# Four attention layers and four feed-forward layers on one core: fewer instructions around the queries and maxima of the last attention, tiles of their own behind the experts, and another order on every engine

## What was changed

It does four things. The first scores of A3 contract over 64 rows instead of 32, and the two groups of a pass share one query tile: `qz` shrinks from four tiles to two, `q_sb` writes each with all 128 rows in one instruction and a column of ones and zeros (`side`) as scale, in A1 and in A3. The negated maxima of two groups are put beside each other in `mx3`, one transpose replaces two matmuls, and one addition replaces two copies. A2 and F3 get tiles of their own in the room of the loaded raw weights (`room`), and every part gets its own `stats`, `mv` and `rstd`; three waits on an earlier part go. `PLAN`, `LAG` and the tables of all engines are new. The tables are cut below; many more entries move.

```diff
-LAG = [3, 2, 3, 2, 2, 4, 4, 3, 4]
+LAG = [3, 2, 5, 2, 2, 4, 7, 5, 5]
...
-PLAN = (steps_of({F0: 4, A0: 0, A1: 8, ROUTE: 12})
+PLAN = (steps_of({F0: 4, A0: 0, A1: 6, ROUTE: 11})
...
-        + steps_of({A2: 0, F2: 6, A3: 10, F3: 14}))
+        + steps_of({A2: 0, F2: 3, A3: 8, F3: 13}))
...
-        qz = sb("qz", [P, 2, G, P])
+        qz = sb("qz", [P, 2, 2, P])
-        stats = [sb(f"stats{n}", [P, 2, STATS]) for n in range(2)]
+        stats = {n: sb(f"stats{n}", [P, 2, STATS]) for n in (A0, F0, A1, ROUTE, A2, F2, A3, F3)}
...
-        mx3 = sb("mx3", [P, G, QW])
+        mx3 = sb("mx3", [P, 2, P])
+        room = packed[3]
+        hid3 = room[:, 0:2 * F].rearrange("p (k n) -> p k n", k=2)
+        hid4 = room[:, 2 * F:4 * F].rearrange("p (k n) -> p k n", k=2)
+        xn2, xnT2, prob2, probT2, oT2 = (room[:, 4 * F + 2 * P * n:4 * F + 2 * P * n + 2 * P].rearrange("p (k n) -> p k n", k=2) for n in range(5))
...
             def q_sb(it, layer):
                 wait(act, layer, "q", it)
-                for g in range(G):
-                    rows = slice(QW * ROWS_OF[g], QW * ROWS_OF[g] + QW)
-                    kw = dict(bias=col["bq_3"][rows]) if layer == A3 else {}
-                    evac(qz[rows, it.k, g, :], bank[R_BANK[1]][rows, 0:P], layer, "q_sb", **kw)
+                for c in range(2):
+                    kw = dict(bias=col["bq_3"][:, c:c + 1]) if layer == A3 else {}
+                    evac(qz[:, it.k, c, :], bank[R_BANK[1]][:, 0:P], layer, "q_sb", scale=col["side"][:, c:c + 1], **kw)
...
                 for a in range(2):
-                    rows = slice(2 * QW * a, 2 * QW * a + 2 * QW) if layer == A1 else slice(QW * (2 * a + c), QW * (2 * a + c) + QW)
-                    pe.matmul(bank[S_BANK[a]][:, :].rearrange("p (h t) -> p h t", h=GH), qz[rows, it.k, 2 * c + a, :], kt[c if layer == A3 else 0][rows, it.b, :, :],
+                    rows = slice(2 * QW * a, 2 * QW * a + 2 * QW)
+                    pe.matmul(bank[S_BANK[a]][:, :].rearrange("p (h t) -> p h t", h=GH), qz[rows, it.k, c, :], kt[c if layer == A3 else 0][rows, it.b, :, :],
...
             def top_T(it, c):
                 wait(pe, A3, "max", it, 2 * c + 2)
                 claim(it, A3, f"m{c}")
-                for a in range(2):
-                    rows = slice(QW * (2 * a + 1 - c), QW * (2 * a + 1 - c) + QW)
-                    mm_ = pe.matmul(bank[S_BANK[0]][rows, 0:P], mx3[:, 2 * c + a, :], ident, start=True, stop=True)
-                mm_.then_inc(E[A3]["mt"].sem, 1)
+                pe.transpose(bank[S_BANK[0]][:, 0:P], mx3[:, c, :], ident).then_inc(E[A3]["mt"].sem, 1)
...
             def m_sb(it, c):
                 wait(dve, A3, "mt", it, c + 1)
-                for a in range(2):
-                    rows = slice(QW * (2 * a + 1 - c), QW * (2 * a + 1 - c) + QW)
-                    dve.tensor_copy(qz[rows, it.k, 2 * c + a, :], bank[S_BANK[0]][rows, 0:P]).then_inc(E[A3]["m_sb"].sem, 1)
+                dve.tensor_tensor(qz[:, it.k, c, :], qz[:, it.k, c, :], bank[S_BANK[0]][:, 0:P], ALU.add).then_inc(E[A3]["m_sb"].sem, 1)
...
 # TensorE's table for A3
-                    [(2, pv, A3, 0)],
-                    [(2, pv, A3, 1), (1, top_T, 0), (2, pv, A3, 2), None, (1, scores, A3, 1), None, (3, y, A3), None, None, (1, scoresT, 0)],
-                    [(0, xt, A3), None, None, (1, top_T, 1), (2, pv, A3, 3), None, None, (0, q, A3), (0, v, A3), None, None, (1, scoresT, 1), (0, scores, A3, 0)]],
+                    [(4, pv, A3, 0), None, None, (3, top_T, 0)],
+                    [(4, pv, A3, 1), None, (4, pv, A3, 2), None, None, None, (3, scores, A3, 1), (5, y, A3), None, (3, scoresT, 0)],
+                    [(2, xt, A3), None, None, (3, top_T, 1), (4, pv, A3, 3), (2, q, A3), (2, v, A3), None, (3, scoresT, 1), (2, scores, A3, 0)]],
...
 # GpSimd's tables for ROUTE and A2
-                    [(2, scatter), None, None, None, None, (0, rs, ROUTE)],
+                    [None, None, (1, rs, ROUTE)],
+                    [(2, scatter)],
...
-                    [(2, fetch_ahead), (2, rs, A2)]],
+                    [(3, rs, A2), (2, fetch_ahead)],
```

More of the change, by code:

```diff
@@ L40 @@
 SLOTS = 4
-PACK_FIRST = dict(ctxT=N, wkT_1=P, wkT_3=P, wvT_13=2 * P, ident=P, ones=P, causal=P, hmask=GH, hm3=2 * GH, one3=2 * GH, bk_3=2 * GH, bq_3=1, gates=8,
+PACK_FIRST = dict(ctxT=N, wkT_1=P, wkT_3=P, wvT_13=2 * P, ident=P, ones=P, causal=P, hmask=GH, hm3=2 * GH, one3=2 * GH, bk_3=2 * GH, side=2, bq_3=2, gates=8,
                   sumsel=P, x=N)
@@ L207, in build @@
         vz = sb("vz", [P, 2, VROW])
-        qz = sb("qz", [P, 2, G, P])
+        qz = sb("qz", [P, 2, 2, P])
         rsum = sb("rsum", [P, 2, P])
-        stats = [sb(f"stats{n}", [P, 2, STATS]) for n in range(2)]
-        mv = [sb(f"mv{n}", [P, 2, 2]) for n in range(2)]
+        stats = {n: sb(f"stats{n}", [P, 2, STATS]) for n in (A0, F0, A1, ROUTE, A2, F2, A3, F3)}
+        mv = {n: sb(f"mv{n}", [P, 2, 2]) for n in stats}
         stats_h = sb("stats_h", [P, 2, STATS])
         mv_h = sb("mv_h", [P, 2, 2])
-        rstd = [sb(f"rstd{n}", [P, 2, 4]) for n in range(2)]
+        rstd = {n: sb(f"rstd{n}", [P, 2, 2]) for n in stats}
         xn = [sb(f"xn{n}", [P, 2, P]) for n in range(2)]
@@ L313, in build @@
             F2: events(F2, **ffn, rs=3, up=1, gelu=1, hid=3, rs_hid=2),
-            A3: events(A3, **{n: c for n, c in att.items() if n != "probs"}, q=1, q_sb=G, v=1, v_sb=1, norm=2, mt=2, m_sb=4),
+            A3: events(A3, **{n: c for n, c in att.items() if n != "probs"}, q=1, q_sb=2, v=1, v_sb=1, norm=2, mt=2, m_sb=2),
             F3: events(F3, **ffn, rs=2, quant=7, up=1, relu=1, square=1, sumsq=1, rh=2, hq=7),
@@ L457, in rs @@
                 pool.wait_ge(ev.sem, ev.at(it, 2))
-                out = xn_all[:, it.b, :] if layer == ROUTE else xn[z][:, k, :]
-                pool.tensor_scalar(out, x_sb[:, it.b, :], mv[z][:, k, 0:1], rstd[z][:, k, 0:1], ALU.subtract, ALU.mult).then_inc(ev.sem, 1)
+                out = xn_all[:, it.b, :] if layer == ROUTE else (xn2 if layer == A2 else xn[SIDE[layer]])[:, k, :]
+                pool.tensor_scalar(out, x_sb[:, it.b, :], mv[layer][:, k, 0:1], rstd[layer][:, k, 0:1], ALU.subtract, ALU.mult).then_inc(ev.sem, 1)
             def norm0(it, g):
@@ L521, in _ @@
                     [],
-                    [],
-                    [],
-                    [(2, fetch_ahead), (2, rs, A2)]],
-                F2: [
-                    [None, (4, rs_hid)],
-                    [],
-                    [],
[L529 to L533, removed]
-                    []],
[L535 to L539, removed]
+                    [(3, rs, A2), (2, fetch_ahead)],
+                    [],
+                    []],
+                F2: [
+                    [(6, rs, F2)],
+                    [(7, rs_hid)],
+                    [],
+                    []],
+                A3: [
+                    [],
+                    [],
+                    [],
+                    [None, (4, rs, A3)]],
+                F3: [
+                    [(4, rs, F3)],
+                    [],
+                    [(5, rms_hid)],
+                    []],
             }
@@ L691, in attention @@
                 return [
[L692 to L695, removed]
+                    [None, None, None, (4, probsT_sb, layer, 2), (3, v_sb, layer), (3, exps, layer, 0), (4, probsT_sb, layer, 3)],
+                    [None, (3, exps, layer, 1)],
+                    [(3, probsT_sb, layer, 0), (2, xt_sb, layer)],
+                    [(3, exps, layer, 2), None, (3, probsT_sb, layer, 1), None, (3, exps, layer, 3), (2, q_sb, layer)]]
             stages = {
                 A0: [
[L699 to L702, removed]
+                    [None, None, (2, probsT_sb, A0, 2), (0, k_sb, 0), None, (1, exps, A0, 0), (0, k_sb, 1), (2, probsT_sb, A0, 3)],
+                    [None, (0, xt_sb, A0), (1, exps, A0, 1), None, (0, q_sb0, 0), (1, probsT_sb, A0, 0)],
+                    [None, None, None, (1, exps, A0, 2), (0, q_sb0, 1), (1, probsT_sb, A0, 1)],
+                    [None, (1, exps, A0, 3)]],
                 F0: [
@@ L711, in _ @@
                     [],
-                    [(0, xt_sb, ROUTE)],
+                    [(1, xt_sb, ROUTE)],
                     []],
@@ L724, in _ @@
                 F2: [
-                    [(1, xt_sb, F2)],
                     [],
-                    [(1, gelu2), (2, hT_sb2)],
+                    [(4, xt_sb, F2)],
+                    [(4, gelu2), (5, hT_sb2)],
                     []],
                 A3: [
+                    [None, None, None, None, (4, exps3, 3)],
                     [],
-                    [],
[L732 to L738, removed]
+                    [None, None, None, (3, exps3, 0)],
+                    [(2, xt_sb, A3), (3, exps3, 1), (2, q_sb, A3), None, None, (2, v_sb, A3), (3, exps3, 2)]],
+                F3: [
+                    [],
+                    [(2, relu3)],
+                    [None, (2, sumsq3)],
```

(47 more changed lines are left out.)

140 lines of the change are left out of this document (68 added, 72 removed).

## The computation

```python
def _L3_xattn_ref(q, k, v, w_q, b_q, w_k, b_k, w_v, b_v, w_o, b_o):     # 16 heads of 8
    qh = _split_heads(q @ w_q.T + b_q)
    kh = _split_heads(k @ w_k.T + b_k)
    vh = _split_heads(v @ w_v.T + b_v)
    scores = jnp.einsum('bhqd,bhkd->bhqk', qh, kh) / jnp.sqrt(jnp.float32(d_k))
    attn = jax.nn.softmax(scores, axis=-1)
    out = jnp.einsum('bhqk,bhkd->bhqd', attn, vh)
    return out.transpose(0, 2, 1, 3).reshape(B, S, H * d) @ w_o.T + b_o
...
x = x + jnp.tanh(g_xattn[0]) * _L0_xattn_ref(_layernorm(x), ctx_1024, ctx_1024, mask_bf0, ...)   # A0, 16 heads of 64, causal
x = x + jnp.tanh(g_ffn[0])   * _L0_ffn_ref(_layernorm(x), ...)                                   # F0, gated, ternary weights
x = x + jnp.tanh(g_xattn[1]) * _L1_xattn_ref(_layernorm(x), ctx_1024, ctx_1024, mask_ik0, ...)   # A1, 16 heads of 8, masked
x = x + jnp.tanh(g_ffn[1])   * _L1_ffn_ref(_layernorm(x), ...)                                   # ROUTE and MOE, 8 experts, top 2
x = x + jnp.tanh(g_xattn[2]) * _L2_xattn_ref(_layernorm(x), ctx_1024, ctx_1024, _lenS2, ...)     # A2, one head, masked
x = x + jnp.tanh(g_ffn[2])   * _L2_ffn_ref(_layernorm(x), ...)                                   # F2, gelu, layernorm inside
x = x + jnp.tanh(g_xattn[3]) * _L3_xattn_ref(_layernorm(x), ctx_1024, ctx_1024, ...)             # A3
x = x + jnp.tanh(g_ffn[3])   * _L3_ffn_ref(_layernorm(x), ...)                                   # F3, quantized, squared relu
```

## Baseline

| stretch, us | what runs | PE busy | DVE busy | ACT busy | POOL busy | granted TensorE clock |
|---|---|---|---|---|---|---|
| 0 to 40 | loads, keys of A1, first items of A0 | 21.92 | 12.21 | 11.21 | 20.89 | 0.98 |
| 40 to 245 | A0, F0, A1, ROUTE | 190.60 | 137.78 | 146.94 | 75.97 | 0.97 to 1.00 |
| 245 to 270 | rows scattered to the experts and fetched | 11.45 | 10.96 | 5.36 | 12.55 | 0.61 |
| 270 to 300 | experts | 30.00 | 5.81 | 11.82 | 0.00 | 0.99 |
| 300 to 380 | end of the experts, A2, F2 filling | 53.79 | 37.90 | 35.04 | 44.87 | 0.65, then 0.84 |
| 380 to 460 | A2, F2, A3, F3 together | 74.63 | 62.34 | 48.80 | 24.04 | 1.00 |
| 460 to 494.3 | last items of A3 and F3 | 16.79 | 25.45 | 12.18 | 5.36 | 0.68 |

### Its profile

The page is one execution under the profiler, slowest core; times in us unless marked ns, Lnnn a source line. Parts: engine busy times, 40 slices in busy tenths (PEclk is TensorE's granted clock), DMA queues, the critical chain, the costliest instruction groups (busy, mean ns, idle before and its releaser), DMA issues.

```text
span 494.3 us, 10110 instructions
## 1 busy us (share of the span) xinstructions
PE 399.2 (81%) x3612; PEld 283.6 (57%) x3612; DVE 292.5 (59%) x875; ACT 271.3 (55%) x813; POOL 183.7 (37%) x295
## 2 busy tenths in 40 slices
PE   3857999999988988999944999158779999988733
PEld 0646777877776644556633998036555666655522
DVE  3153476667768777656561122735345666888985
ACT  3235666676767687877702433332656765555522
POOL 4185244424433221354471000788454422221211
PEclk9998999999999999999965999655799999999965
DMA  8990000000000030000003321100000000000001
GB/s 337 386 366 4 2 1 2 1 3 1 2 1 1 10 121 1 2 18 18 13 31 102 96 87 38 38 27 21 1 1 1 1 1 3 3 1 2 2 0 42
DMA packets 7135, 22.11 MB, mean 45 GB/s; under 512 B 1215, under 2 KB 3503, under 8 KB 6575
## 3 DMA queue, kind: packets, MB, share of 16 engines
q1 hardware_dynamic: 6063, 19.38, 10.7%
q0 software_dynamic: 1024, 2.10, 1.4%
HBM read 14.59 MB, written 6.88 MB: 43 GB/s over the span
## 4 chain that ended last, share of the span: by engine, by line
PE 61%; ACT 10%; POOL 9%; DVE 8%; issue 6%; DMA 3%; SPq 0%; POOLq 0%; DVEq 0%; ACTq 0%
PE bank L839 7%; PE bank L911 6%; PE bank L869 5%; PE bank L1034 4%; ACT prob L562 4%; PE bank L857 3%; PE bank L1025 3%; DVE mx L1239 3%; PE bank L822 3%; PE bank L920 3%; PE bank L879 3%; POOL moe_rows L485 3%; PE bank L810 3%; PE bank L906 3%; PE bank L801 2%
## 5 line engine op out<-in xcount | busy, mean ns | idle before, releaser
L1239 DVE TENSOR_REDUCE mx<-bank 128x4 f32<-128x512 f32 x96 | 64.8, 686 | 43.2 <-PE bank L839 28.8
L562 ACT ACTIVATE prob<-bank,mx 128x128 f32<-128x128 f32 x256 | 82.4, 387 | 9.2 <-DVE mx L1239 9.2
L547 ACT ACTIVATE probT<-bank 128x512 f32<-128x512 f32 (+1 forms) x72 | 41.6, 578 | 34.9 <-PE bank L869 31.3
L465 POOL TENSOR_TENSOR prob<-prob,rden 128x512 f32<-128x512 f32 x32 | 33.3, 1040 | 70.6 <-DVE rden L1263 70.6
L869 PE MATMUL bank<-pack,prob 128*128 128x128 f32 x256 | 41.0, 283 | 10.5 <-POOL prob L465 5.8
L438 POOL TENSOR_SCALAR rstd<-mv 128x1 f32<-128x1 f32 x64 | 13.2, 206 | 86.9 <-DVE mv L1215 83.2
L440 POOL TENSOR_TENSOR rstd<-rstd,minus_half 128x1 f32<-128x1 f32 x72 | 40.6, 564 | 6.0
L547 ACT ACTIVATE xnT<-bank 128x128 f32<-128x128 f32 x48 | 13.6, 284 | 47.2 <-PE bank L801 47.2
L869 PEld LDWEIGHTS bank<-pack,prob 128*128 128x128 f32 x256 | 28.4, 143 | 18.7 <-POOL prob L465 6.8
L459 POOL TENSOR_SCALAR xn<-pack,mv,rstd 128x128 f32<-128x128 f32 x40 | 33.1, 827 | 7.1 <-POOL rstd L440 6.9
L485 POOL DMA_INDIRECT moe_rows<-yrows_d,row_of x16 | 16.0, 999 | 51.8 <-DMA yrows_d<-o_n 47.8
(11 more groups left out here) (229 smaller groups left out, 980.8 us busy)
## 6 DMA issues: line engine op xcount, KB each, us to landing
yrows_d<-moe_rows SPq DMA_DIRECT2D x2, 1510.0 KB, 21.5
pack<-pack_d SPq DMA_DIRECT2D x1, 2112.0 KB, 15.8
expert<-experts_d SPq DMA_DIRECT2D x4, 514.0 KB, 9.4
pack<-experts_d SPq DMA_DIRECT2D x4, 514.0 KB, 4.2
pack<-pack_d SPq DMA_DIRECT2D x1, 2048.0 KB, 10.5
xrows_d<-moe_rows SPq DMA_DIRECT2D x1, 1080.0 KB, 21.6
moe_rows<-xrows_d SPq DMA_DIRECT2D x8, 135.0 KB, 3.0
yrows_d<-o_n SPq DMA_DIRECT2D x8, 135.0 KB, 1.8
```

The costliest lines, as they stand in the source:

```text
L465: pool.tensor_tensor(part, part, r.to_broadcast([P, GH, P]), ALU.mult).then_inc(E[A0]["norm"].sem, 1)
L547: act.activation(dst, src, ACT.Identity if kw else ACT.Copy, **kw).then_inc(E[layer][name].sem, 1)
L562: act.activation(prob[:, g % 2, P * j:P * j + P], bank[S_BANK[g % 2]][:, P * j:P * j + P], ACT.Exp, bias=mx[:, g % 2, j:j + 1], **kw).then ...
L1239: dve.tensor_reduce(out, bank[S_BANK[g % 2]][:, :].rearrange("p (h t) -> p h t", h=GH), AX.X, ALU.max, negate=True).then_inc(E[layer]["max ...
```

## Expected

TensorE bounds the first pipeline, GpSimd the stretch from experts to second pipeline, TensorE and VectorE the overlapped second. 497.7 less 6 (maxima), 1 (queries) and 3 (order) gives about 488 us, between 478 and 498.

## Measured

Run time went down by 2.5%.

The changed kernel takes 484.45 us (median of 4 runs, 484.17 to 485.65) against 497.17 us for the kernel before on the same chip: a ratio of 0.9746, with a 95% interval from 0.9711 to 0.9781, so 2.5% faster. The profiled span fell from 494.3 to 482.6 us.

What follows compares the result with a forecast made beforehand.

Steps and rivals of the forecast that it cites:

- The maxima: Second pipeline's path: sixteen additions replace 32 copies, VectorE loses 4.6 us; with the shorter chain 6 us.
- the shorter chain: Second pipeline, from the maxima to the transposed scores: 1 to 2 us less.
- TensorE's time for the maxima: TensorE spends 6.6 us on the maxima; sixteen transposes should take about half, 3 us less.
- ScalarE's queries: A3's 11.5 us of query instructions halved, 5.8 us less, A1 similar; beside a full TensorE at most 1 us.
- The 64 rows: First scores contracting over 64 rows keep their 512 columns each, so they were given no time.
- GpSimd's chain after the experts: Between experts and second pipeline: same row fetches and normalizations, so its 21 us stay.
- The new order: Both pipelines: 3 us, from TensorE's idle time (2.1 and 4.4 of 40 us) and a shorter wait for scattered rows.
- What bounds the rounds: Second pipeline with all parts overlapping: TensorE and VectorE share the bound, busy 35.63 and 35.86 of 40 us.
- The way to a slower kernel: Waiting instructions head a full engine: half a microsecond in about 45 steps, 22 us, giving 513 us; slower by over 1%: 0.1.

## Review

### Why the prediction was right in its time and where its sum was off

The forecast was 488 us, between 478 and 498, and faster by over 1%; measured were 484.45 us against 497.17, 2.5% faster. The main cause lies in the last attention (A3), once it overlaps with the parts around it. There TensorE is the fullest engine, and the time of a batch item, a round, is TensorE's own work and its waits on the way from the first scores through VectorE's maxima, TensorE's transpose and VectorE's write into the query tile. The change shortened both, by fewer instructions and by a better place for them. Seven rounds fell from 80.4 to 74.0 us, and with them TensorE's busy time from 75.75 to 70.46 us and its idle time from 4.7 to 3.5 (70.46 and 3.5 by the kernel with the shared tiles, whose order and rounds are the same, as the trace of the changed one lacks six matmuls). With the maxima alone put back to two matmuls and two copies the kernel took 490.14 us, 5.7 more; with VectorE's old order alone behind the experts it took 488.58 us, 4.1 more.

- **The maxima: right in their total, not in its parts.** The sum gave 6 us: all of the 4.6 us of VectorE's copies that go, and 1 to 2 us for the shorter chain. The maxima put back cost 5.7 us. But splitting each addition in two, 4.5 us of added VectorE time, cost only 2.3 us, and the other 3.3 us came with TensorE's second matmul. That the total fits is in part luck. The additions took 280 ns, as the copies of 286 ns had. TensorE's time for the maxima was to fall by 3 us and fell by 2.0 (6.6 to 4.6 us).
- **ScalarE's queries: too much work saved, and no time that can be seen.** The step said that A3's 11.5 us would be halved, and the second attention (A1) save as much. A3 went to 6.5 us and A1 from 8.5 to 5.4: 8.1 us in all, because an instruction went from 358 to 454 ns in A3 and from 266 to 410 in A1 with the scale column. In time it was allowed 1 us. With queries, maxima and 32-row scores old the kernel took 491.78 us, with the maxima alone old 490.14, so 1.6 us are left for queries and 64 rows together, and the traces show them at the first scores. The Trainium skill, page "ScalarE: Activation LUTs", section "What ACT_TABLE_LOAD costs", says that each operand of one value per partition adds about 93 ns. In A3 the rows agree: the bias alone added 92 ns (266 to 358), and the scale beside it 96 more (358 to 454). In A1 they do so for the first two items alone (358 to 368 ns with the scale); for the other six the instruction took 413 to 445 ns, and no run shows why.
- **The 64 rows: right for an instruction, not for the round.** They were given no time. The first scores of the two passes took 639 and 640 ns with 32 rows, 596 and 641 with 64. The Trainium skill, page "TensorE: Matmul & The Clock Gate", section "Step-by-step: what each phase is for", says that throughput is purely N cycles, one column of the moving operand per cycle; the 640 and 641 ns agree, the other pass was 43 ns shorter. And beside its neighbours each pass with 64 rows took 0.2 us less, 0.4 us of a round of 10.7 us in which TensorE names no wait.
- **GpSimd's chain after the experts: right.** It took 21.0 us before and 20.5 after.
- **The new order: mis-sized, and taken from the wrong place.** The sum gave it 3 us, out of TensorE's idle time and the wait for the scattered rows. Putting back every table cost 5.9 us: 1.3 in the first pipeline, which includes the scattered rows, and 4.6 behind the experts, of which VectorE's table alone is 4.1. In the seven rounds the old tables cost 2.8 us, and 2.1 of these were busy time of TensorE (72.52 against 70.46 us for 882 and 883 matmuls): the same work, less overlapped. Only 0.7 us were its idle time.
- **What bounds the rounds: only partly right.** They were said to be shared by TensorE and VectorE as the fullest engines. TensorE was busy for 75.75 of 80.4 us, but VectorE for 61.29. VectorE acts on the time through its queue: a maximum that stands behind the quantization of the last feed-forward part (F3) is late though the engine has idle time elsewhere. With its old order put back TensorE waited 1.39 us for the maxima where it had waited 0.80, and nearly all of the 3.1 us by which seven rounds grew was waiting. The Trainium skill, page "PSUM — Partial Sum Buffer", section "Engine vs sequencer instructions", calls VectorE's queue a strict FIFO, and the rows agree: the second maximum at 430.83 us ran behind the small F3 instructions of 430.51 and 430.75.
- **The way to a slower kernel: there in small.** It was to be half a microsecond in each of about 45 steps, for an instruction that waits at the head of a full engine. In four rounds a transpose on TensorE does wait up to 0.7 us for ScalarE to empty a bank, 2.3 us in all against 0.9 before. Every group of tables put back still made the kernel slower, so the new order wins more than this.

Instructions and order nearly add: 7.3 and 5.9 us put back one at a time, 12.5 us between the medians of 496.95 and 484.45. The tiles of their own made no difference that can be told (485.18 us with the shared ones).

### What to carry to other kernels

When a stage is set by one nearly full engine and the chain that goes back and forth between it and another in-order engine, look at each handover in the timeline and ask what stands ahead of it in the queue: the order of VectorE's instructions alone was worth 4.1 us here, against 5.7 for the instructions removed from the chain. Work removed from such a chain counts by what of it lies between two waits (half of VectorE's 4.5 us here), and work removed beside it hardly at all. An order can win busy time of the full engine too, so its idle time does not bound what an order can win. And count an engine's instructions before comparing its idle time in two traces: six missing matmuls made TensorE look as idle after the change as before it.

### What the runs showed of the hardware that was not expected

A ScalarE instruction of 128 columns that reads both a scale and a bias from a column took 454 ns over 128 partitions. With the bias alone it took 366 ns there (writing bf16) and 358 over 32 partitions, with neither 282 and 266. With a column as scale alone it took 358 to 368 ns in two items and 413 to 445 in six. A column in place of two instructions on parts of the rows saved 43% of ScalarE's busy time in A3 (11.5 to 6.5 us) and not half; the sixteen instructions add up to 7.3 us, but the two of a pair overlap. On VectorE the number of partitions made no difference: 286 ns for a copy of 32 rows, 280 ns for an addition over 128, and 282 ns for one over 64. On TensorE the first scores over 32 rows took 2.15 us from the start of the transposed scores ahead of them to the next transpose, and over 64 rows 1.96.
